# Patch rows turned on TensorE and token rows spread by small products, in an eight-core image-tower kernel

### Which function is being tuned?

```python
def layernorm(x, eps=1e-5):
    m, v = x.mean(-1, keepdims=True), x.var(-1, keepdims=True)
    return (x - m) / sqrt(v + eps)

# tokenizer: 64 images, 36 patches of 768 values each, D = 256
z = layernorm(patches) * ln1_g + ln1_b
z = z @ W_proj + b_proj
z = layernorm(z) * ln2_g + ln2_b
h = concatenate([cls_token, z], axis=1) + pos_emb          # 37 tokens
# causal attention, 16 heads of 16, linear distance decay
n = layernorm(h)
Q, K, V = n @ Wq.T + bq, n @ Wk.T + bk, n @ Wv.T + bv
s = Q @ K.T / 4 ; s = where(j > i, -inf, s - (i - j))
h = h + softmax(s) @ V @ Wo.T + bo
# feed-forward: int8 rows times int8 columns
q_l, s_l = quantise_rows(layernorm(h)) ; q_r, s_r = quantise_columns(rhs)
out = h + (q_l @ q_r) * s_l * s_r
```

### Which lines change?

The rows of tile 0 are no longer loaded. TensorE turns its six 128-column chunks into two PSUM banks once the columns are there, and VectorE takes the statistics from PSUM. `token_rows` (112 x 1024) is replaced by `token_source` (39 x 368: the sources and a 0/1 matrix) and two more row vectors; two f32 products spread position plus shift and the gain, a third the output bias, and ScalarE copies them to SBUF. The projection bias moves from the last chunk to a product that opens the accumulation. Tile 1's columns are now loaded ahead of its rows, and the row vectors right behind the constants.

```diff
             sp.dma_start(consts_sb[:], consts).then_inc(s_const, 16)
-            load_rows(0)
+            sp.dma_start(rowv[:], row_vecs).then_inc(s_rowv, 16)
             load_columns(0)
...
-            sp.dma_start(rowv[:], row_vecs).then_inc(s_rowv, 16)
-            load_rows(1)
-            load_columns(1)
-            sp.dma_start(tokr[:].rearrange("p a d -> p (a d)"), token_rows).then_inc(s_tokr, 16)
+            sp.dma_start(toks[:], token_source).then_inc(s_toks, 16)
+            load_columns(1)
+            load_rows(1)
             load_columns(2)
             load_rows(2)
...
-            pool.wait_ge(s_tokr, 16)
-            pool.tensor_tensor(pos[:], tokr[:, 1, :], tokr[:, 2, :], ALU.add).then_inc(s_pos, 1)
...
+            def token_evac():
+                act.wait_ge(s_spread, 1)
+                act.activation(gain[:], ps[0:MAXR, SPREAD_BANK, D:2 * D], ACT.Copy).then_inc(s_gain, 1)
+                act.activation(pos[:], ps[0:MAXR, SPREAD_BANK, 0:D], ACT.Copy).then_inc(s_pos, 1)
+            def bo_evac():
+                act.wait_ge(s_bo_mm, 1)
+                act.activation(bo[:], ps[0:MAXR, BO_BANK, 0:D], ACT.Copy, accum_out=bsum[:]).then_inc(s_bo, 1)
             musig_evac(0)
             sc_evac()
+            token_evac()
             musig_evac(1)
+            bo_evac()
             musig_evac(2)
...
-                    if t == 0 and k == KC - 1:
-                        pe.wait_ge(s_rowv, 16)
-                        pe.wait_ge(s_sel, 1)
-                        pe.matmul(ps[SC:SC + 2, bank_of["proj", 0, 0], 0:D], sel[:], rowv[:, 0:D], start=False,
-                                  stop=False, skip_group_check=True)
...
+            def projection_bias():
+                bank("proj", 0, 0)
+                pe.wait_ge(s_rowv, 16)
+                pe.wait_ge(s_sel, 1)
+                pe.matmul(ps[0:SC + 2, bank_of["proj", 0, 0], 0:D], sel[:], rowv[:, 0:D], start=True, stop=False)
+            def turned_rows():
+                pe.wait_ge(s_const, 16)
+                pe.wait_ge(s_xc[0], 16)
+                for part in range(2):
+                    for k in range(KC // 2):
+                        mm = pe.transpose(ps[0:ROWS[0], TURNED_BANK[part], k * P:(k + 1) * P],
+                                          xc[0][:, part * KC // 2 + k, :], ident[:])
+                    mm.then_inc(s_turned, 1)
+            def token_rows():
+                pe.wait_ge(s_toks, 16)
+                pe.matmul(ps[0:MAXR, SPREAD_BANK, 0:D], toks[:, D:], toks[:, 0:D], start=True, stop=True)
+                pe.matmul(ps[0:MAXR, SPREAD_BANK, D:2 * D], ones[0:1, 0:MAXR], rowv[:, D:2 * D], start=True,
+                          stop=True).then_inc(s_spread, 1)
+            def bo_rows():
+                pe.matmul(ps[0:MAXR, BO_BANK, 0:D], ones[0:1, 0:MAXR], rowv[:, 2 * D:3 * D], start=True,
+                          stop=True).then_inc(s_bo_mm, 1)
...
+            turned_rows()
+            projection_bias()
             proj(0, 0)
             proj(0, 1)
             norm_rows(0)
+            token_rows()
             centre(0)
             proj(1, 0)
             norm_rows(1)
             proj(1, 1)
+            bo_rows()
             centre(1)
...
+                if n == 1 and t == 0:
+                    for k in range(2):
+                        dve.wait_ge(s_turned, k + 1)
+                        stats_at[n, t] = mark(dve.bn_stats(st1[0:r, t, k, :],
+                                                           ps[0:r, TURNED_BANK[k], 0:PATCH_DIM // 2]))
+                    return
```

More of the change, by code:

```diff
@@ L63, in build_program @@
     x_cols = given("x_cols", [P, KC * N_TOK])
-    x_rows = given("x_rows", [sum(LOAD_ROWS), PATCH_DIM])
+    x_rows = given("x_rows", [sum(LOAD_ROWS[1:]), PATCH_DIM])
     w_proj = given("w_proj", [P, KC * D])
     consts = given("consts", [P, N_SMALL + P + N_MASKS])
-    row_vecs = given("row_vecs", [1, D])
-    token_rows = given("token_rows", [MAXR, 4 * D])
+    row_vecs = given("row_vecs", [1, 3 * D])
+    token_source = given("token_source", [TOKENS + 2, D + MAXR])
     w_attn = given("w_attn", [P, 4 * DC * D])
@@ L89, in build_program @@
     rep = sb("rep", [P, SPAN], BF16)
-    rowv = sb("rowv", [1, D])
-    tokr = sb("tokr", [MAXR, 4, D])
+    rowv = sb("rowv", [1, 3 * D])
+    toks = sb("toks", [TOKENS + 2, D + MAXR])
     pos = sb("pos", [MAXR, D])
+    gain = sb("gain", [MAXR, D])
+    bo = sb("bo", [MAXR, D])
     wraw = sb("wraw", [P, KC, D])
     xg = [sb(f"xg{t}", [P, KC, PROJ_COLS[t]]) for t in range(TILES)]
-    sel = sb("sel", [1, 2])
+    sel = sb("sel", [1, SC + 2])
     ones = sb("ones", [P, P])
@@ L118, in build_program @@
     xc = [sb(f"xc{t}", [P, KC, ROWS[t]]) for t in range(TILES)]
-    xr = [sb(f"xr{t}", [MAXR, PATCH_DIM]) for t in range(TILES)]
+    xr = [None] + [sb(f"xr{t}", [MAXR, PATCH_DIM]) for t in range(1, TILES)]
     st1 = sb("st1", [P, TILES, 2, 6])
@@ L149, in build_program @@
     res = sb("res", [P, TILES, D])
-    s_rowv, s_const, s_tokr = sem("s_rowv"), sem("s_const"), sem("s_tokr")
+    s_rowv, s_const, s_toks = sem("s_rowv"), sem("s_const"), sem("s_toks")
     s_wproj = [sem("s_wproj0"), sem("s_wproj1")]
@@ L155, in build_program @@
     s_xc = [sem(f"s_xc{t}") for t in range(TILES)]
-    s_xr = [sem(f"s_xr{t}") for t in range(TILES)]
+    s_xr = [None] + [sem(f"s_xr{t}") for t in range(1, TILES)]
+    s_turned = sem("s_turned")
     s_out = sem("s_out")
@@ L163, in build_program @@
     s_sel, s_wsum, s_wmean, s_woc = sem("s_sel"), sem("s_wsum"), sem("s_wmean"), sem("s_woc")
-    s_clear, s_pos, s_masks = sem("s_clear"), sem("s_pos"), sem("s_masks")
+    s_clear, s_spread, s_bo_mm, s_pos, s_gain, s_bo, s_masks = (sem("s_clear"), sem("s_spread"), sem("s_bo_mm"), sem("s_pos"),
+                                                                 sem("s_gain"), sem("s_bo"), sem("s_masks"))
     s_ones, s_fscale, s_fqt, s_fq_mm, s_fq = (sem("s_ones"), sem("s_fscale"), sem("s_fqt"), sem("s_fq_mm"),
@@ L198, in build_program @@
     MUSIG_BANK = (OUT_BANK, SCORE + 1, SCORE + 2)
+    TURNED_BANK = (SCORE, SCORE + 2)
+    SPREAD_BANK, BO_BANK = SCORE + 3, SCORE
     IDLE = {("qt", 0): 1}
@@ L226, in load_rows @@
             def load_rows(t):
-                sp.dma_start(xr[t][0:LOAD_ROWS[t], :],
-                             x_rows[LOAD_FIRST[t]:LOAD_FIRST[t] + LOAD_ROWS[t], :]).then_inc(s_xr[t], 16)
+                first = LOAD_FIRST[t] - LOAD_ROWS[0]
+                sp.dma_start(xr[t][0:LOAD_ROWS[t], :], x_rows[first:first + LOAD_ROWS[t], :]).then_inc(s_xr[t], 16)
             sp.dma_start(consts_sb[:], consts).then_inc(s_const, 16)
-            load_rows(0)
+            sp.dma_start(rowv[:], row_vecs).then_inc(s_rowv, 16)
             load_columns(0)
@@ L278, in centred_weights @@
             def centred_weights():
-                pool.wait_ge(s_wsum, DC + 1)
+                pool.wait_ge(s_wsum, DC)
+                pool.wait_ge(s_bo, 1)
                 pool.tensor_scalar(wmean[:], wsum[:], -1.0 / D, None, ALU.mult).then_inc(s_wmean, 1)
@@ L289, in centred_weights @@
                                        ALU.add).then_inc(s_woc, 1)
-                step(pool.tensor_scalar(ob[:], tokr[:, 3, :], bmean[:, 0:1], None, ALU.add))
+                step(pool.tensor_scalar(ob[:], bo[:], bmean[:, 0:1], None, ALU.add))
             def residual_rows(t):
@@ L466, in output_sums @@
                     act.wait_ge(s_wsum, c + 1)
-                act.wait_ge(s_tokr, 16)
-                act.activation(summed[0:MAXR, :], tokr[:, 3, :], ACT.Copy, accum_out=bsum[:]).then_inc(s_wsum, 1)
+            def token_evac():
[5 more added lines that the diff above has]
+                act.activation(bo[:], ps[0:MAXR, BO_BANK, 0:D], ACT.Copy, accum_out=bsum[:]).then_inc(s_bo, 1)
             musig_evac(0)
             sc_evac()
+            token_evac()
             musig_evac(1)
+            bo_evac()
             musig_evac(2)
@@ L559, in proj @@
                 for k in range(part * KC // 2, (part + 1) * KC // 2):
-                    if t == 0 and k == KC - 1:
-                        pe.wait_ge(s_rowv, 16)
-                        pe.wait_ge(s_sel, 1)
-                        pe.matmul(ps[SC:SC + 2, bank_of["proj", 0, 0], 0:D], sel[:], rowv[:, 0:D], start=False,
-                                  stop=False, skip_group_check=True)
                     mm = pe.matmul(ps[0:PROJ_COLS[t], bank_of["proj", t, 0], 0:D], xg[t][:, k, :], wraw[:, k, :],
-                                   start=(k == 0), stop=(t == 0 and k == KC - 1))
+                                   start=(t > 0 and k == 0), stop=(t == 0 and k == KC - 1))
                 if t == 0 and part == 1:
                     mm.then_inc(s_proj_const, 1)
+            def projection_bias():
[19 more added lines that the diff above has]
+                          stop=True).then_inc(s_bo_mm, 1)
             def norm_rows(t):
                 pe.wait_ge(s_musig, t + 1)
-                if t == 0:
```

(28 more changed lines are left out.)

### Where does the old version spend its time?

One profiled execution on the slowest core, in us unless ns is written; L12 is line 12 of the kernel. 1 busy time (PEld: TensorE's weight loads), 2 busy tenths in 40 slices (PEclk: granted clock), 3 DMA queues, 4 the chain that ended last, 5 costly groups with the idle time before them and its releaser, 6 DMA issues.

```text
span 64.1 us, 1702 instructions; the slowest of 8 cores (60.4 to 64.1 us)
## 1 busy us (share of the span) xinstructions
PE 51.3 (80%) x536; PEld 37.4 (58%) x536; DVE 30.8 (48%) x95; ACT 23.7 (37%) x65; POOL 33.2 (52%) x68
## 2 busy tenths in 40 slices
PE   1997039999599999959987996999999999928400
PEld 1995036603273755539966965989899786614100
DVE  0060660081049416592756309048492267995950
ACT  3400000000300101835986669916758941164100
POOL 4989612009698404627089900000888888677200
PEclk9999955555555699999999999999999999999555
DMA  0595999999994000000000000000000000000023
GB/s 0 127 175 144 232 285 269 240 251 241 301 349 183 12 0 5 0 0 10 5 0 0 0 10 5 0 0 0 10 0 10 0 0 0 0 0 0 5 80 115
DMA packets 2138, 4.91 MB, mean 77 GB/s; under 512 B 257, under 2 KB 818, under 8 KB 2130
## 3 DMA queue, kind: packets, MB, share of 16 engines
q1 hardware_dynamic: 2130, 4.81, 28.9%
HBM read 4.50 MB, written 0.31 MB: 75 GB/s over the span
## 4 chain that ended last, share of the span: by engine, by line
PE 61%; DMA 10%; issue 7%; ACT 6%; POOL 5%; DVE 2%; SPq 2%; DVEq 1%; POOLq 1%; ACTq 0%
PE ps L565 21%; DMA wraw<-w_proj 10%; PE ps L613 9%; PE ps L624 7%; PE ps L671 6%; ACT KK L396 4%; PE ps L656 4%; PE ps L583 4%; PE ps L692 3%; POOL rstd L314 3%; PE ps L575 2%; PE ps L563 1%; PE ps L644 1%; PE ps L637 1%; POOL above L313 1%
## 5 line engine op out<-in xcount | busy, mean ns | idle before, releaser
L565 PE MATMUL ps<-wraw,xg 128*111 128x256 f32 (+1 forms) x36 | 13.7, 537 | 3.0 <-DMA wraw<-w_proj 3.0
L565 PEld LDWEIGHTS ps<-wraw,xg 128*111 128x111 f32 (+1 forms) x36 | 7.9, 240 | 8.1 <-issue 6.2
L380 ACT ACTIVATE musig_t<-ps 2x111 f32<-2x111 f32 (+1 forms) x3 | 0.7, 246 | 22.4 <-PE ps L575 22.4
L613 PE MATMUL ps<-hT,wa 128*128 128x111 f32 (+1 forms) x48 | 5.9, 275 | 1.0 <-ACT hT L387 0.7
L613 PEld LDWEIGHTS ps<-hT,wa 128*128 128x128 f32 x48 | 5.6, 192 | 1.3 <-issue 1.3
L314 POOL TENSOR_TENSOR rstd<-above,powers 111x1 f32<-111x1 f32 (+1 forms) x9 | 5.4, 595 | 1.7 <-POOL above L313 0.5
L717 PE MATMUL ps<-ones 128*128 128x128 f32 x24 | 4.5, 374 | 1.4 <-POOL ones L328 1.4
L275 POOL TENSOR_TENSOR xg<-xc,consts_sb 128x666 f32<-128x666 f32 x2 | 2.6, 1298 | 5.1 <-DMA xc<-x_cols 5.1
L717 PEld LDWEIGHTS ps<-ones 128*128 128x128 f32 x24 | 4.4, 286 | 1.4 <-issue 1.4
L266 POOL TENSOR_SCALAR frnd<-ft,fscale 128x256 f32<-128x256 f32 x2 | 1.0, 480 | 8.1 <-DVE fscale L927 8.1
L764 DVE BATCH_NORM_STATS2 st<-xr 111x6 f32<-111x384 f32 (+1 forms) x6 | 3.0, 549 | 4.1 <-DMA xr<-x_rows 4.1
(11 more groups left out here) (103 smaller groups left out, 96.7 us busy)
## 6 DMA issues: line engine op xcount, KB each, us to landing
wraw<-w_proj SPq DMA_DIRECT2D x2, 384.0 KB, 7.5
wa<-w_attn SPq DMA_DIRECT2D x1, 768.0 KB, 13.7
xr<-x_rows SPq DMA_DIRECT2D x2, 336.0 KB, 10.9
xc<-x_cols SPq DMA_DIRECT2D x2, 333.0 KB, 11.0
tokr<-token_rows SPq DMA_DIRECT2D x1, 448.0 KB, 11.5
wa<-w_attn SPq DMA_DIRECT2D x1, 256.0 KB, 13.6
ft<-ffn_t SPq DMA_DIRECT2D x1, 256.0 KB, 13.5
xr<-x_rows SPq DMA_DIRECT2D x1, 240.0 KB, 3.3
```

The lines of the kernel that those rows point to most:

```text
L565: mm = pe.matmul(ps[0:PROJ_COLS[t], bank_of["proj", t, 0], 0:D], xg[t][:, k, :], wraw[:, k, :], start=(k == 0), stop=(t == 0 and k == KC - 1))
L613: mm = pe.matmul(ps[:, k_bank, c * ROWS[t]:(c + 1) * ROWS[t]], wa[:, which, k, c * P:(c + 1) * P], hT[:, k, imgs(t), 0:TOKENS], start=(k = ...
```

### What were the times without the change?

| what | value |
|---|---|
| time, median of 3 runs | 65.33 us (64.99 to 65.40) |
| profiled execution, its own time | 65.85 us |
| span of the slowest core (core 7) in it | 64.1 us |
| spans of all cores | 60.4 to 64.1 us |
| core 7: TensorE / VectorE / ScalarE / GpSimd busy | 51.3 / 30.8 / 23.7 / 33.2 us |
| core 7, 9 to 21 us: granted TensorE clock | 0.50 |
| core 7, 9 to 13 us: moved by DMA | 265 GB/s |
| core 7: constants / columns of tile 0 / first weights used | 3.27 / 6.97 / 9.00 us |
| load of `xr` of tile 0 / `tokr` | 240 / 448 KB |
| load of a half of `w_proj` / `xr` or `xc` of tile 1 | 384 / about 335 KB |

### What did the forecast say?

TensorE was taken to bound the kernel until attention, through w_proj's landing and its clock. Full-clock cores end 1.5 us before core 5, near 59.3 us; slowest span 60.6 us, plus 1.3 to 1.7 us, gives 62.1 us, range 60.2 to 64.2.

### Did it help?

The edit saved 4.1% of the run time.

The changed kernel takes 63.05 us (median of 6 runs, 62.17 to 65.48) beside 65.43 us for the kernel before on the same chips (6 runs, 64.99 to 66.39). The ratio is 0.9587 with a 95% interval of 0.9479 to 0.9695; it leaves out executions in which one die ran slower than the other, which the two medians do not. The profiled execution took 62.71 us.

A forecast was written before the change was run, and what follows sets the result against it.

The forecast's parts named there:

- Until attention begins, TensorE bounds the kernel, through the landing of `w_proj` and then its own clock: Before attention: TensorE sets the pace, idling 3.04 us for the projection weights on core 7, then projecting at clock 0.50.
- The clock costs the slowest core up to 3.9 us: Projections to last centring: core 7 at half clock finishes at 27.45 us, core 5 with its clock at 23.57 us.
- The turns and the bias product fill the wait, and the full clock survives on most cores: Before the first projection: 2.4 us of added TensorE work leaves almost no idle stretch, so most cores keep full clock.
- The slowest of eight may still lose part of its clock: Whole kernel, no place named: partial clock loss on the slowest core, so span 60.6 us although full-clock cores end near 59.3.
- Weights about 1 us sooner, start near 8.2 us; tile 1 and 2 data 2.4 us sooner; a full-clock core ends near 59.3 us: Loads: 240 KB less ahead of the weights; sooner tile data removes core 5's 0.67 us wait; full-clock end 1.5 us earlier.
- the middle products: Mid-kernel: three added products cost 1.8 us at full clock, 0.6 us of it hidden in the wait for centring rows.
- later waits: After core 5's 0.67 us wait for scaled patches: its further data waits also vanish with sooner tile data; no size given.
- 0.3 us a turn, 2.4 us with the bias product; 0.6 us net for the middle products: TensorE costs: six turns plus 0.59 us bias product before projection; three mid-kernel products, 1.8 us less 0.6 and 0.59 us.
- The other side: Slower outcome: turns fail to hold the clock, projections run at half clock, added products cost double; 66.3 us, slower 0.08.

### Why was the prediction right, and where it was not?

The time, 63.05 us, lies inside the 60.2 to 64.2 us forecast and 0.95 us above the 62.1 us given as likeliest. The direction was right, and both mechanisms are real: data come sooner, and the clock survives the projections. Their weights, and the place where clock is lost, were not, and several misses offset each other.

**Main cause.** The kernel is faster because it loads 630 KB less (240 KB of tile 0's rows and 448 KB of repeated token rows, replaced by some 58 KB) ahead of tile 2's patch rows, whose statistics VectorE, in the order of its program, takes before it finishes tile 0's tokens. These statistics start at a median of 15.47 us instead of 17.97 us. With the 688 KB loaded again into unread tiles the kernel took 68.51 us, slower than before, though six of eight cores still had the full clock from 9 to 21 us. With TensorE's waits filled with products on ones in both, so that the clock is mostly taken out of the comparison, the bytes were worth 3.0 us on the changed kernel (64.38 against 61.35 us), and old against new kernel came to 2.65 us (64.00 against 61.35 us). The 61.35 us was measured on another chip than the 64.38 and 64.00 us; the kernel before took 65.78 us beside it and 65.64 us beside them, so the tenths are not certain. The clock is the second part, and its account nearly closes at nothing: it cost the kernel before about 1.6 us (65.64 against 64.00 us with the waits filled), and the changed kernel, which keeps it in the projections, loses 1.7 us of it afterwards (63.05 against 61.35 us).

**Until attention begins, TensorE bounds the kernel, through the landing of `w_proj` and then its own clock.** Right for six of the eight cores of the kernel before, the slowest among them: there the chain that ended last runs from the load of `w_proj` through TensorE's products, on core 7 from 9.00 to 27.45 us. It no longer held once the clock was kept. On all eight cores of the changed kernel that chain runs through the load of tile 2's rows.

**The clock costs the slowest core up to 3.9 us.** This step failed in its weight. Of the 3.5 us of span that the forecast took off (64.1 to 60.6 us), 1.5 us were for the data and 2.0 us for the clock. It took the 3.9 us between two cores at the last centring, but a core at full clock soon meets the load bound, the landing of tile 2's rows: on the full-clock core 5 before, tile 0's normalised tokens came at 23.66 us, 5.52 us behind the start of tile 2's statistics, and TensorE waited 0.64 us for them. Filling TensorE's waits, early and late, with the loads as they were gave 64.00 us beside 65.64 us, so the clock was worth about 1.6 us on the old loads. Twenty products on ones at the start instead of twelve, and nothing else changed, gave 66.24 us, with single executions from 63.66 to 66.89 us; that shows no gain and excludes none, as four of the eight cores of the traced execution lost the clock later all the same.

**The turns and the bias product fill the wait, and the full clock survives on most cores.** Right for the projections: all eight cores were at 1.00 up to 21 us. Without the turns the kernel took 64.51 us, and one core that idled 2.23 us before the weights ran the next 4 us at 0.50. The Trainium skill's "TensorE: Matmul & The Clock Gate" (Part 1, "HAM oscillation — how this bites in real kernels") tells of products that start slow after each wait for a DMA; this core agrees. Whether that early loss made the 64.51 us stays open, as the slowest core of that kernel's traced execution (62.9 us) lost its clock after 24 us.

**The slowest of eight may still lose part of its clock: a span of 60.6 us in place of 59.3 us.** A little too small, and no place was named for it. The place is about 24.7 to 28 us on two cores and about 23 to 26.4 us on a third, behind the waits for tile 0's tokens and their turned copy, which a faster TensorE now reaches before they are ready. These cores ended at 60.5 to 61.2 us beside 58.3 to 59.4 us. Six products on ones in those waits took the kernel from 63.05 to 61.35 us, 1.7 us where 1.3 us were allowed. That is 0.4 us of the miss of 0.95 us. The rest is in the full-clock cores: with the waits filled the slowest of the eight in the traced execution had a span of 59.7 us, not 59.3 us, and the time was 1.6 us above it, not 1.5 us.

**Weights about 1 us sooner, start near 8.2 us; tile 1 and 2 data 2.4 us sooner; a full-clock core ends near 59.3 us.** Measured: start at 8.03 us in the mean of eight cores, 8.77 before; tile 2's statistics 2.5 us sooner; 58.3 to 59.4 us. The 59.3 us is right partly by luck. It stands 1.5 us below core 5, and the terms with a number give 0.64 us (0.58 for the start, 0.67 for the wait and 0.59 for the bias product, less 1.2 for the middle products); the rest was "later waits" without a size. The 2.4 us was the right number in the wrong place: it was set against short waits of TensorE, which stayed in part (0.46 us for tile 1's scaled columns, 0.83 us for its deviations on core 0), while it moved the load that starts the chain to attention.

**0.3 us a turn, 2.4 us with the bias product; 0.6 us net for the middle products.** Both sums too dear. Six turns took 0.82 us on core 0, so 0.14 us each, and the bias product 0.67 us. The spread products end inside the wait for the centring rows: from the end of the statistics product to the end of tile 0's centring it is 1.36 us on core 0 after and 1.36 us on core 5 before. They cost nothing there. So products priced too high made up for data waits priced too low.

**The other side**, 66.3 us with slow projections and dear products, did not occur. The kernel that was slower than before, 68.51 us, was so with cheap products, and all six of its late cores lost the clock behind the projections, four of them after a full clock up to 21 us.

### What carries over to other kernels?

Follow the last load that a later stage needs through the program order of the engine that reads it: here the statistics of the third tile stood ahead of the first tile's norm, so the bytes ahead of that load delayed attention. Whether VectorE could as well take those statistics after tile 0's norm, with no byte saved, was not tried; TensorE, with waits of its own for tile 1's data, was on core 0 only 0.33 us from being the bound. When a change makes TensorE earlier, ask where it will now wait, since the dense work behind that wait may run at half clock; bytes can then cost more than their own time (688 KB cost 5.5 us, 63.05 to 68.51 us, and 3.0 us with the waits filled, 61.35 to 64.38 us). With eight cores and the slowest deciding, compare spans of cores at full clock to price the data path, and the spread of the spans to price the clock.

### What was not expected of the hardware?

In one pair of cores, a clock lost late cost more than one lost early. The kernel before ran its projections at 0.50 on core 7, with a mean clock of 0.857 and a span of 64.1 us. The changed kernel with its 688 KB loaded again kept the clock there on core 2 and lost it at 28.5 us; its mean clock was higher, 0.892, and its span longer, 66.9 us. Tile 2's statistics began alike, at 19.13 and 19.38 us. The slow products of the first filled what were waits for data elsewhere: from 9.00 to 27.45 us its TensorE idled 0.74 us, where the full-clock core 5 of the same execution idled 2.44 us from the start of its projections to the end of its last centring.

Two products with short contraction that stand on different partitions ran at the same time. The output-bias product reads partition 0 and the centring product partitions 96 and 97; on core 0 of the changed kernel their records coincide:

```profile
16.55 0.47 PE L606 MATMUL ps<-rowv,ones 1*112 1x256 f32 x1
16.56 0.46 PE L620 MATMUL ps<-sc,musig_t 2*111 2x256 f32 x1
16.86 0.37 PE L606 MATMUL ps<-rowv,ones 1*112 1x256 f32 x1
16.86 0.37 PE L620 MATMUL ps<-sc,musig_t 2*111 2x256 f32 x1
17.17 1.55 PE L575 MATMUL ps<-wraw,xg 128*111 128x256 f32 x6
```

The next projection starts 0.61 us behind the first centring record (16.56 to 17.17 us), as on core 5 before, where the centring stood alone (18.23 to 18.84 us). So the added product was free there. The Trainium skill's "TensorEngine Tiling (Array Packing)" (Key Properties) says that different tiles of the array can load weights and multiply in parallel; these records agree, though no run here shows how the two products were placed in the array.

A turn by `transpose` leaves one record of about 0.27 us (74 columns of data, 128 x 128 f32 moving) where an f32 product leaves two, and six of them took 0.82 us.
